# Value products of two score columns in one run, with a fourth probability buffer

## The diff under test

The value products of columns n-3 and n-2 are both issued behind the first head of an odd column n; even columns have none. The probability buffers become four. The fourth lies in the memory of the second sequence's q and k planes, and the first exponential into it waits until they are stored. The copy of b3 that lay there gets memory of its own; to make room, the routing tiles pos and picked share memory with logit and slot_e.

```diff
-        pos = sb("pos", [PART, NT, E], F32)
-        picked = sb("picked", [PART, TOPK, NT, E], F32)
+        pos = logit
...
+        picked = slot_e.rearrange("p a s e -> p (a s e)")[:, 0:TOPK * NT * E].rearrange("p (k t e) -> p k t e", k=TOPK,
+                                                                                        e=E)
...
-        b3_all = planes1.rearrange("p k t -> p (k t)").bitcast(F32)[:, 0:E * D]
+        b3_all = sb("b3_all", [PART, E * D], F32)[:, :]
...
+        def prob(n):
+
+            if n % 4 == 3:
+                return planes1.rearrange("p k t -> p (k t)").bitcast(F32).rearrange("p (j n) -> p j n", j=G4)
+            return probs[:, n % 4]
...
-                    p = probs[:, n % 3, :, at:at + PART]
+                    p = prob(n)[:, :, at:at + PART]
...
-                        if n >= 3 and j0 == 0:
-                            act.wait_ge(pv_done, n - 2)
-                        act.activation(probs[:, n % 3, j0:j0 + heads, at:BANK],
+                        if n == 3 and j0 == 0:
+                            act.wait_ge(qk_store[1], 16)
+                        if n >= 4 and j0 == 0:
+                            act.wait_ge(pv_done, n - 3)
+                        act.activation(prob(n)[:, j0:j0 + heads, at:BANK],
...
-                                       v_aug[:, tile, G4 * (g % GPB) + j, :], probs[:, n % 3, j, a:z],
+                                       v_aug[:, tile, G4 * (g % GPB) + j, :], prob(n)[:, j, a:z],
...
-                            if j == 1 and n >= 2 and n not in (MID, MID + 1):
+                            if j == 1 and n % 2 and n >= 3 and n != MID + 1:
+                                prob_values(n - 3)
                                 prob_values(n - 2)
```

## The computation

```python
xn = layernorm(x)
# attention: 16 heads of 8 features, a rotary part of 32 that all heads share
scores = (einsum('bqhd,bkhd->bhqk', q, k) + einsum('bqr,bkr->bqk', q_rope, k_rope)[:, None]) / sqrt(8 + 32)
w      = softmax(where(causal, -inf, scores))
attn   = einsum('bhqk,bkhd->bqhd', w, v).reshape(B, T, 128) @ W_o
# experts: 8, the best 2 of each token, hidden width 256
h      = silu(xn @ W1[e].T + b1[e]) * (xn @ W2[e].T + b2[e])
ffn    = sum over the two of softmax weight * (h @ W3[e].T + b3[e])
out    = x + attn + ffn
```

## Baseline

| | |
|---|---|
| median of 3 runs | 428.93 us (426.16 to 430.74) |
| profiled execution, own time | 430.0 us |
| its span in the trace | 428.2 us |
| TensorE busy in the span | 361.4 us (84%) |
| VectorE busy | 284.2 us (66%) |
| ScalarE busy | 238.5 us (56%) |
| GpSimd busy | 120.5 us (28%) |
| chain that ended last, TensorE / VectorE | 57% / 16% |
| value products (L992) | x816, 82.1 us busy, 8.8 us idle before them |
| scores (L1040, from stack_b) | x288, 78.6 us busy, none idle before them |

### Its profile

The page is one execution under the profiler, slowest core; times in us unless marked ns, Lnnn a source line. Parts: engine busy times, 40 slices in busy tenths (PEclk is TensorE's granted clock), DMA queues, the critical chain, the costliest instruction groups (busy, mean ns, idle before and its releaser), DMA issues.

```text
span 428.2 us, 7931 instructions
## 1 busy us (share of the span) xinstructions
PE 361.4 (84%) x2760; PEld 188.5 (44%) x2761; DVE 284.2 (66%) x599; ACT 238.5 (56%) x425; POOL 120.5 (28%) x149
## 2 busy tenths in 40 slices
PE   0999567959888988998688999998999999898795
PEld 0479223313423343344333888885533333332242
DVE  3787688786978777666265545456688888887011
ACT  1356086145545656776377534346566666574882
POOL 1000345000487584021002000002706626722201
PEclk9999769689988999999699999999999999999998
DMA  8959625530083037228410011122920740110100
GB/s 283 372 212 183 133 58 131 114 78 2 13 190 92 32 91 172 74 64 188 73 51 26 0 49 49 54 78 73 192 40 27 172 65 26 28 28 1 51 24 26
DMA packets 36135, 38.67 MB, mean 90 GB/s; under 512 B 3432, under 2 KB 27624, under 8 KB 35464
## 3 DMA queue, kind: packets, MB, share of 16 engines
q1 hardware_dynamic: 33768, 33.37, 32.1%
q0 software_dynamic: 2048, 4.20, 3.8%
q10 hardware_dynamic: 288, 0.69, 0.4%
HBM read 14.00 MB, written 11.67 MB: 60 GB/s over the span
## 4 chain that ended last, share of the span: by engine, by line
PE 57%; DVE 16%; issue 8%; DMA 6%; POOL 5%; ACT 5%; SPq 3%; DVEq 0%; POOLq 0%; ACTq 0%
PE ps L992 13%; PE ps L1040 8%; DVE maxima L1340 6%; PE ps L914 5%; DVE maxima L1345 5%; PE ps L869 5%; PE ps L924 4%; POOL xbuf L608 4%; PE ps L859 3%; ACT probs L758 3%; PE ps L860 2%; PE ps L861 2%; PE ps L915 2%; DMA stack_a<-rope_s 2%; SPq L461 2%
## 5 line engine op out<-in xcount | busy, mean ns | idle before, releaser
L758 ACT ACTIVATE probs<-ps 128x512 f32<-128x512 f32 (+1 forms) x304 | 163.5, 578 | 108.6 <-PE ps L1040 105.0
L1340 DVE TENSOR_REDUCE maxima<-ps 128x1 f32<-128x1024 f32 (+3 forms) x128 | 126.7, 1020 | 43.7 <-PE ps L917 42.7
L630 POOL TENSOR_SCALAR_AFFINE_SELECT probs<-probs 128x512 f32<-128x512 f32 x64 | 40.6, 637 | 232.4 <-ACT probs L758 232.3
L992 PE MATMUL ps<-probs,v_aug 128*9 128x512 f32 (+3 forms) x816 | 82.1, 480 | 8.8 <-ACT o_sb L717 5.4
L1040 PE MATMUL ps<-stack_b 122*128 122x512 f16 (+3 forms) x288 | 78.6, 334 | 0.0
L1345 DVE TENSOR_REDUCE maxima<-ps 128x2 f32<-128x256 f32 (+1 forms) x64 | 51.0, 823 | 21.0 <-PE ps L926 20.7
L914 PE MATMUL ps<-stack_b 120*128 120x512 f16 x96 | 37.9, 395 | 9.1 <-DVE maxima L1340 8.7
L691 ACT ACTIVATE silu<-ps,b_e,scales 128x256 f32<-128x256 f32 x48 | 24.5, 561 | 29.8 <-PE ps L861 29.8
L1286 DVE SCALAR_TENSOR_TENSOR hid<-ps,b_t,silu 128x256 f32<-128x256 f32 x48 | 21.0, 480 | 28.1 <-PE ps L869 24.2
L1040 PEld LDWEIGHTS ps<-stack_b 122*128 122x128 f16 x288 | 24.9, 99 | 25.2 <-ACT probs L758 10.6
L619 POOL DMA_INDIRECT y_in<-ybuf,rows_i x32 | 32.3, 1010 | 7.2 <-issue 7.2
(11 more groups left out here) (159 smaller groups left out, 457.8 us busy)
## 6 DMA issues: line engine op xcount, KB each, us to landing
stack_b<-rope_s SPq DMA_DIRECT2D x12, 512.0 KB
xbuf<-zeros SPq DMA_DIRECT2D x1, 3072.0 KB, 20.3
stack_b<-rope_s SPq DMA_DIRECT2D x12, 256.0 KB
xin<-xbuf SPq DMA_DIRECT2D x24, 128.0 KB, 2.2
ybuf<-xs SPq DMA_DIRECT2D x6, 512.0 KB, 3.2
raw<-w SPq DMA_DIRECT2D x2, 1024.0 KB, 8.8
qkbuf<-planes SPq DMA_DIRECT2D x2, 1024.0 KB, 5.5
stack_a<-rope_s SPq DMA_DIRECT2D x6, 256.0 KB, 7.4
```

What stands on the lines that cost most here:

```text
L630: pool.affine_select(out=p, in_=p, compare_op=ALU.is_ge, fill=0.0, base=0, pattern=[[0, G4], [1, PART]], channel_multiplier=-1).then_inc(m ...
L758: act.activation(probs[:, n % 3, j0:j0 + heads, at:BANK], bank(sbank[u], 0, heads * width).rearrange("p (j n) -> p j n", j=heads), ACT.Exp ...
L992: mm = pe.matmul(bank(b, a, z, p0=32 * j, p1=32 * j + HD + 1), v_aug[:, tile, G4 * (g % GPB) + j, :], probs[:, n % 3, j, a:z], start=(kt = ...
L1340: ins = dve.tensor_reduce(maxima[:, g % 2, j, i:i + 1], ps[:, b0 * BANK:b0 * BANK + (i + 1) * PART], AX.X, ALU.max)
```

## Forecast, written ahead of the run

The prediction took TensorE to bound the attention. Saved turns (9 us) and shorter waits for bank 7 and the mask made 16 us together; less 7 us for the starved ring, 9 us remained: 420 us, range 411 to 429.

## Timing with the edit

The edit cost 0.94% of the run time.

The changed kernel takes 434.45 us (median of 6 runs, 430.44 to 437.78) against 429.35 us before (median of 6, 426.16 to 430.86). The ratio is 1.0094, with a 95% interval of 1.0058 to 1.0130; it leaves out the run of 437.78 us, which is in the slow state. The kernel became slower by 5 us going by the medians, by 4 us going by the ratio, where 9 us less were forecast. The profiled execution is the quickest of the six (430.44 us, span 428.7 us), and its mean granted clock is 0.962 where the profile before has 0.948, so its span says little. What follows compares stretches of the second sequence, where the granted clock is 1.00 in both kernels.

A forecast was written before the change was run, and what follows sets the result against it.

The forecast's parts named there:

- TensorE bounds the kernel: In the attention on both sides of the expert block: TensorE is busy 84% of the span, VectorE 66%, ScalarE 56%.
- the starved ring: Ring of maxima between TensorE and VectorE: paired wide columns leave VectorE dry, then TensorE waits; 7 us of the gain lost.
- The saved turns: TensorE's switches from fp16 scores to fp32 value products and back: 46 fewer at 0.2 us each, 9 us gained.
- The wait for the eviction of bank 7: Ahead of TensorE's value products: chunks' first products move one column later, so nearly all of 5.4 us goes.
- The wait for the mask: Ahead of TensorE's value products: each pair's older column no longer waits for its mask, so half of 3.3 us goes.
- the strongest way to the other side: Starved ring adds 1.5 us at half of 46 pairs, 20 us of waits for maxima: 433 us; no separate chance given.
- the double run: Value products of two wide columns back to back: estimated to keep TensorE from ring and scores for about 2 us.
- the fourth buffer and the moved memory: Fourth probability buffer loosens ScalarE's wait; aliases and b3's own memory move nothing on the path; no time counted.

## Looking back

### Why the prediction was wrong

Forecast were 420 us; measured 434.45 us, a ratio of 1.0094 (1.0058 to 1.0130).

The main cause: the value products were the work with which TensorE bridged VectorE's reductions. Between the scores of the attention TensorE also computes scores for a later group, of which VectorE takes the maxima; they go through a ring of two slots. In every timeline here TensorE runs its matmuls in the order of the program, and with two slots it can be ahead of VectorE by two results at most. With the products of one column in every column, TensorE had products to do between the ring's pieces. With both in the odd column, the even column hands ring work to VectorE faster than it is reduced and TensorE waits; the odd one keeps TensorE on products and VectorE runs dry. Neither gets the time back. In the trace the ring's wait rose from 11.6 us at 17 places to 20.8 us at 44, and one group of the second sequence from 32.89 to 33.87 us although TensorE's busy time in it fell by 0.5 us. The proof is the relieved VectorE: with reductions of half the length, which leave half of the scores out of the maxima, the pairs took 403.28 us against 407.76 us for the old order, 4.5 us less, where with full reductions they took 5 us more.

The step that failed is the first: "TensorE bounds the kernel", read from a busy share of 84% against 66%, from which it followed that nearly all time taken off TensorE comes off the kernel and that the starved ring takes back only 7 us. In one group of four heads of the second sequence, before the change, VectorE is busy 28.02 of 32.89 us, and halving its reductions alone took 21 us off the kernel (428.58 to 407.76). Two engines coupled by two slots set the pace together, and what TensorE saves is worth only what it saves while VectorE is also fed. The Trainium skill, in "Trainium Kernel Development and Optimization", section Best Practices, says to judge how near a kernel is to its limit by other measures than the matmul busy share. This case agrees that this share misleads: from the first transpose of maxima to the last in the second sequence, at a granted clock of 1.00 in both kernels, TensorE is less busy (90.45 against 92.20 us, in 681 matmul records against 689), and the stretch is 3.2 us longer.

The other terms, one by one. The saved turns, from scores to value products and back: 0.2 us each was counted, 9 us in all. The size was about right, but its larger part was read from a line that shows something else. The scores at 332.09 were followed by ring work after 0.29 us instead of 0.17. By the rows this was a wait for VectorE, whose second reduction ends at 332.32, 0.06 us before the ring work starts:

```profile
330.23 2.09 DVE L1345 TENSOR_REDUCE maxima<-ps 128x2 f32<-128x768 f32 x2 [0.59 <-PE ps L926]
```

In the changed kernel the same scores, again straight behind value products, take 0.17 us until the next matmul:

```profile
332.01 0.34 PE L1049 MATMUL ps<-stack_b 122*128 122x384 f16 x1
332.18 0.27 PE L933 MATMUL ps<-stack_b 120*128 120x256 f16 x1
```

What a turn costs stands at the two ends of the run of products. Before it, scores of 512 queries hold TensorE 0.31 us (338.84 to 339.15 before), where they hold it 0.22 us ahead of ring work (346.33 to 346.55): 0.09 us.

```profile
338.84 0.38 PE L1040 MATMUL ps<-stack_b 122*128 122x512 f16 x1
339.15 0.62 PE L992 MATMUL ps<-probs,v_aug 128*9 128x256 f32 x8
...
346.33 0.38 PE L1040 MATMUL ps<-stack_b 122*128 122x512 f16 x1
346.55 0.38 PE L914 MATMUL ps<-stack_b 120*128 120x512 f16 x1
```

At its end, a joined run of two 512-wide columns holds TensorE 1.84 us and two single ones 2 x 0.98 = 1.96 us: 0.12 us. Together that is 0.21 us a turn, an estimated 9.7 us over 46 turns; that the forecast's 0.2 us came so near is in part luck. That there is a cost agrees with "TensorEngine Tiling (Array Packing)" of the Trainium skill, section Tiling Modes, by which a change of tiling mode drains the engine; the drain itself has no row here.

- The wait for the eviction of bank 7, in which the value products add up, 5.4 us, went as forecast, but 2.5 us of waiting for the same eviction came up before the transposes of its result. The wait for the mask fell from 3.3 to 0.8 us.
- The starved ring was named, with an allowance of 7 us, and as the strongest way to the other side, with 20 us of waits and 433 us. The time came out near that way; its own product does not come out, as 1.5 us at half of 46 pairs is 34.5 us. The allowance was far too small. If the saved turns and the waits had come in full, 15 us (9.7 + 5.4 + 2.5 - 2.5), the ring would have taken some 20 us to end 5 us slower. That is an estimate from a remainder: the rows show TensorE's waits for maxima up by 10.9 us in all (24.5 to 35.4), and even with VectorE relieved the pairs gained only 4.5 us, so part of the 15 us may never have come. And the cause was put into the length of the double run. With the products of a pair set two heads apart the kernel took 434.41 us, and with only the narrow columns paired (a run of 0.77 us) 430.19 us, ratio 1.0047 (1.0020 to 1.0075): the empty column between matters too.
- That the fourth buffer and the moved memory touch nothing was right: with them alone the kernel took 427.87 us against 428.47.

Of the 5.1 us, the second sequence shows 3.2 at equal clock: from its first transpose of maxima to its last, 294.12 to 393.59 us before is 99.47 us, 291.59 to 394.29 after is 102.70 us. The kernel with the memory alone was profiled at nearly the clock of the changed one (0.960 and 0.962): it spans 425.1 us against 428.7, 3.6 us less, and takes 99.47 us for the same stretch. So at like clock most of the loss is in the second sequence; where the rest of the 5.1 us lies is not shown. The clock doesn't account for the loss: its mean over the six runs of the changed kernel is 0.954, over 19 runs of the kernel before 0.956.

### What to carry to other kernels

Work that seems to interrupt an in-order engine may be the filler that hides its consumer's time: before bunching it, look at what the engine does next in the place that becomes empty, and at how many results may be in flight. Here, where one engine was 94% and its partner 85% busy in a group and two slots lay between them, even spacing was worth more than saved switches. A cheap test is to relieve the partner and see whether the change's sign turns.

### What the runs showed of the hardware

Two small VectorE operations that take 0.17 us each took nearly four times that in the changed kernel, and each ended together with an instruction of GpSimd. VectorE's split of the maxima before, at the end of a group:

```profile
360.01 0.17 DVE L1387 TENSOR_SCALAR max_s<-maxima 128x16 f16<-128x16 f32 x1
360.22 0.17 DVE L1389 SCALAR_TENSOR_TENSOR max_s<-maxima,max_s 128x16 f16<-128x16 f32 x1
```

After, with GpSimd's gather and mask in the same timeline:

```profile
359.90 0.63 DVE L1397 TENSOR_SCALAR max_s<-maxima 128x16 f16<-128x16 f32 x1
360.57 0.67 DVE L1399 SCALAR_TENSOR_TENSOR max_s<-maxima,max_s 128x16 f16<-128x16 f32 x1
```

```profile
359.52 1.01 POOL L626 DMA_INDIRECT y_in<-ybuf,rows_i  x1 [0.16 <-issue]
360.56 0.64 POOL L637 TENSOR_SCALAR_AFFINE_SELECT planes<-planes 128x512 f32<-128x512 f32 x1
```

The first ends as the gather ends (360.53) and the second as the mask ends (360.57 + 0.67 = 361.24 against 361.20). But GpSimd's company alone isn't enough. Before, a gather runs beside both operations too, and they take 0.17 us each:

```profile
359.97 1.01 POOL L619 DMA_INDIRECT y_in<-ybuf,rows_i  x1 [0.16 <-issue]
```

Which part of GpSimd's instruction holds VectorE is not shown. Over the whole span these 32 operations rose from 7.2 to 9.7 us. That is at most a part of the loss: with only the narrow columns paired they took 7.2 us, as before, and the kernel was slower all the same.
